# A criss-cross attention and whitening kernel: part of the row aggregation placed inside the value stage, v stores issued later, a split in twelve pieces

**Profile.** One profiled execution on the slowest core, in us unless ns is written; L12 is line 12 of the kernel. 1 busy time (PEld: TensorE's weight loads), 2 busy tenths in 40 slices (PEclk: granted clock), 3 DMA queues, 4 the chain that ended last, 5 costly groups with the idle time before them and its releaser, 6 DMA issues.

```text
span 5445.3 us, 97912 instructions
## 1 busy us (share of the span) xinstructions
PE 4735.9 (87%) x41538; PEld 3741.1 (69%) x41538; DVE 3159.6 (58%) x3927; ACT 2209.5 (41%) x2895; POOL 1362.2 (25%) x1067
## 2 busy tenths in 40 slices
PE   8987999789988998799989998899889997687776
PEld 5777777776778677777777677867777777543333
DVE  6645774567556754577457755675557645533333
ACT  3543355235523453335523552345333542233332
POOL 1640056003710263005500471026301550000000
PEclk9998999899998999799989998899989998799999
DMA  6579857995799668985799569966897579699999
GB/s 224 183 211 290 277 154 224 277 301 166 219 241 289 214 201 210 277 274 154 220 279 305 154 216 245 288 215 206 221 291 259 168 217 282 211 403 428 427 428 406
DMA packets 862336, 1395.92 MB, mean 256 GB/s; under 512 B 42544, under 2 KB 731216, under 8 KB 830160
## 3 DMA queue, kind: packets, MB, share of 16 engines
q1 hardware_dynamic: 647536, 898.83, 57.7%
q10 hardware_dynamic: 214368, 490.83, 24.2%
HBM read 898.21 MB, written 453.55 MB: 248 GB/s over the span
## 4 chain that ended last, share of the span: by engine, by line
PE 49%; DMA 29%; POOL 7%; ACT 6%; DVE 5%; SPq 2%; issue 2%; ACTq 0%; DVEq 0%
PE pair L919 17%; DMA att<-y_dram 10%; PE bank L950 9%; PE pair L993 8%; DMA vbuf<-v_dram 8%; DMA xs<-v_dram 7%; POOL xs L414 4%; PE misc L1013 3%; POOL pbuf L428 3%; ACT qk L521 3%; DVE qk L709 2%; DMA xt<-v_dram 2%; PE bank L1003 2%; ACT xs L475 2%; PE bank L942 2%
## 5 line engine op out<-in xcount | busy, mean ns | idle before, releaser
L919 PE MATMUL pair<-wv_hi,xs 128*128 128x512 f32 x4608 | 1571.2, 406 | 99.4 <-POOL xs L414 93.8
L414 POOL TENSOR_TENSOR xs<-xt,xs 128x512 fp32r<-128x512 f32 x576 | 884.9, 1537 | 3064.1 <-ACT xs L475 3063.5
L811 DVE SCALAR_TENSOR_TENSOR qk<-pair,cst,qk 128x768 f32<-128x768 f32 x768 | 781.4, 1018 | 729.3 <-PE pair L993 727.7
L919 PEld LDWEIGHTS pair<-wv_hi,xs 128*128 128x128 f32 x4608 | 880.0, 191 | 322.7 <-POOL xs L414 91.2
L919 PE MATMUL pair<-wv_lo,xs 128*128 128x512 f32 x2304 | 914.3, 397 | 0.0
L679 DVE SCALAR_TENSOR_TENSOR vbuf<-pair,cst,vbuf 128x512 f16<-128x512 f32 x576 | 405.4, 745 | 600.1 <-ACT vbuf L482 600.1
L475 ACT CAST xs<-xt 128x512 fp32r<-128x512 f32 x576 | 378.8, 659 | 782.1 <-PE pair L919 611.0
L609 ACT ACTIVATE ytr<-bank,cst 128x512 f16<-128x512 f32 x384 | 262.6, 686 | 1007.6 <-PE bank L1003 512.8
L993 PE MATMUL pair<-att,vbuf 96*128 96x96 f16 x6144 | 350.1, 222 | 179.2 <-DMA vbuf<-v_dram 178.1
L880 DVE TENSOR_SCALAR att<-pair,cst 128x384 f32<-128x384 f32 x384 | 237.3, 618 | 459.7 <-PE pair L1041 459.7
L950 PE MATMUL bank<-att,wqk 128*128 128x384 f32 x1536 | 500.4, 487 | 0.0
(11 more groups left out here) (138 smaller groups left out, 6439.6 us busy)
## 6 DMA issues: line engine op xcount, KB each, us to landing
att<-x SPq DMA_DIRECT2D x192, 768.0 KB, 6.3
xt<-x SPq DMA_DIRECT2D x288, 512.0 KB, 4.2
v_dram<-vbuf ACTq DMA_DIRECT2D x288, 512.0 KB, 5.2
qk<-x SPq DMA_DIRECT2D x192, 768.0 KB, 10.7
y_dram<-qk ACTq DMA_DIRECT2D x192, 768.0 KB, 8.4
out<-att ACTq DMA_DIRECT2D x128, 1152.0 KB, 18.7
att<-y_dram SPq DMA_DIRECT2D x120, 1152.0 KB, 18.1
xt<-v_dram SPq DMA_DIRECT2D x256, 384.0 KB, 9.2
```

What stands on the lines that cost most here:

```text
L414: pool.tensor_tensor(xs[:, q, 1, :, :], xt[:, t % 2, :, q::SUB], xs[:, q, 0, :, :].bitcast(F32), ALU.subtract).then_inc(xs_lo, 1)
L811: nc.vector.scalar_tensor_tensor(dst, part, v_down, dst, ALU.mult, ALU.add).then_inc(pair_free, 1)
L919: last = nc.tensor.matmul(pair[:, t % 2, q, :], lhs, rhs, start=i == 0, stop=i == len(terms) - 1)
```

**Timings so far.**

| what | value |
|---|---|
| time, median of 3 runs | 5433.53 us (5433.3 to 5444.62) |
| the profiled execution's own time | 5447.07 us |
| its span | 5445.3 us |
| PE busy | 4735.9 us, 87% of the span |
| DVE / ACT / POOL busy | 3159.6 / 2209.5 / 1362.2 us |
| moved by DMA | 1395.92 MB |
| granted clock, mean | 0.94 |

**Task.**

```python
q = einsum('nchw,oc->nohw', x, wq) + bq          # 64 channels
k = einsum('nchw,oc->nohw', x, wk) + bk          # 64 channels
v = einsum('nchw,oc->nohw', x, wv) + bv          # 512 channels
e_row = einsum('ncyx,ncyi->niyx', q, k)
e_col = where(diag, -1e30, einsum('ncyx,ncix->niyx', q, k))
a_row, a_col = split(softmax(concat([e_row, e_col], 1), 1))
out = einsum('niyx,ncyi->ncyx', a_row, v) + einsum('niyx,ncix->ncyx', a_col, v)
y = gamma * out + x
```

**Modification.** 18 of the 24 row groups of chunks 0 and 1 (10 of chunk 0, 8 of chunk 1) are loaded, multiplied and accumulated in tiles 25 to 34 of the value stage, one or two in a tile. They use one buffer of their own and one in the place of `ytr`, and the two PSUM banks of `misc`. The third stage then has 78 groups in place of 96, in a list; the transposes and products of chunk 0 come two blocks to a group. In the value stage, ACT issues the store of v tile t - 1 after the first cast of tile t + 1 instead of ahead of it, and the split of the columns of q and k is done in twelve pieces of 8 lines (ACT, then DVE) instead of six of 16, the first of each tile ahead of that store.

```diff
     PAIR_A = NT
-    PAIR_USES = PAIR_A + KC * 2 * NG
-    PAIR_READY = KC * 2 * NG
+    EARLY = {25: ((0, 0), (0, 1)), 26: ((0, 2), (0, 3)), 27: ((0, 4), (0, 5)), 28: ((0, 6), (0, 7)), 29: ((0, 8),),
+             30: ((1, 0), (1, 1)), 31: ((1, 2), (1, 3)), 32: ((1, 4), (1, 5)), 33: ((0, 9), (1, 6)), 34: ((1, 7),)}
+    EARLY_GROUPS = [group for t in sorted(EARLY) for group in EARLY[t]]
+    NE = len(EARLY_GROUPS)
+    GROUPS_LEFT = [(1, 8), (1, 9), (0, 10), (1, 10), (0, 11), (1, 11)]
+    GROUPS_LEFT += [(cc, a) for cc in range(2) for a in range(NG, 2 * NG)]
+    GROUPS_LEFT += [(cc, a) for cc in range(2, KC) for a in range(2 * NG)]
+    NA = len(GROUPS_LEFT)
+    DONE = [max(k for k, (c, a) in enumerate(GROUPS_LEFT) if c == cc) + 1 for cc in range(KC)]
+    assert sorted(EARLY_GROUPS + GROUPS_LEFT) == [(cc, a) for cc in range(KC) for a in range(2 * NG)]
+    PAIR_USES = PAIR_A + NA
+    PAIR_READY = NA
     LINES = 2 * NG
...
-    TURN_AT, GRAM_AT = 1, 4
     VS = 6
-    RES = {cc * 2 * NG + 3 * p + TURN_AT + 3 + VS: (cc + 1, p) for cc in range(1, KC - 1) for p in range(YP)}
-    assert GRAM_AT + NB <= 2 * NG and 2 * NG % VS == 0
+    TURNS = {DONE[0] + 1 + b // 2: ((0, b - b % 2), (0, b - b % 2 + 1)) for b in range(NB)}
+    PRODUCTS = {k + 2: blocks for k, blocks in TURNS.items()}
+    for cc in range(1, KC - 1):
+        TURNS.update({DONE[cc] + 1 + b: ((cc, b),) for b in range(NB)})
+        PRODUCTS.update({DONE[cc] + 4 + b: ((cc, b),) for b in range(NB)})
+    RES = {k + 1 + VS: (blocks[0][0] + 2, p) for p in range(YP) for k, blocks in TURNS.items()
+           if blocks[0][0] < KC - 2 and any(b == 3 * p + 2 for _, b in blocks)}
+    assert max(PRODUCTS) < NA and max(RES) < NA and NA % VS == 0 and max(EARLY) < NT
...
+        vearly = ctx.enter_context(nc.sbuf_tensor("vearly", [P, R * 2 * P], F16))
+        vin_early = [ytr[:, :, :, 0:2 * P].rearrange("p u s c -> p (u s) c"), vearly[:, :].rearrange("p (r c) -> p r c", r=R)]
...
+                def wait_rows_stored(g):
+                    for u in range(2):
+                        last = (3 * g + 2 - u) // 2
+                        sp.wait_ge(v_stored[u], n * (8 * NT) + (last * 16 + 32))
+
+                def load_early(j):
+                    cc, g = EARLY_GROUPS[j]
+                    if j >= 2:
+                        sp.wait_ge(early_ready, n * NE + (j - 1))
+                    wait_rows_stored(g)
+                    sp.dma_start(vin_early[j % 2][0:H, :, :], v_rows[n, cc, :, g * R:(g + 1) * R, :]).then_inc(early_loaded[j % 2], 16)
+
                 for t in range(X_AHEAD, NT):
                     sp.wait_ge(xs_lo, n * UNITS + (t - 1) * SUB)
                     load_x(t)
                     if 0 <= t - R_LOAD < 2 * YP:
                         load_residual(*divmod(t - R_LOAD, YP))
...
+                    for group in EARLY.get(t - 1, ()):
+                        load_early(EARLY_GROUPS.index(group))
+
+                def load_v(k):
+                    cc, a = GROUPS_LEFT[k]
+                    o, g = divmod(a, NG)
+                    if k >= VS:
+                        sp.wait_ge(pair_ready, n * PAIR_READY + (k - VS + 1))
+                    elif k == 2:
                         sp.wait_ge(unit_read, n * UNITS + (UNITS + 4))
-                    elif a == 4:
+                        wait_rows_stored(g)
+                    elif k == 4:
                         for u in range(2):
                             sp.wait_ge(v_stored[u], n * (8 * NT) + (8 * NT + 16))
-                    lines = (v_rows, v_cols)[g // NG][n, cc, :, g % NG * R:(g % NG + 1) * R, :]
-                    sp.dma_start(vin[a % VS][0:H, :, :], lines).then_inc(v_loaded[a % VS], 16)
+                    lines = (v_rows, v_cols)[o][n, cc, :, g * R:(g + 1) * R, :]
+                    sp.dma_start(vin[k % VS][0:H, :, :], lines).then_inc(v_loaded[k % VS], 16)
 
                 sp.wait_ge(xs_lo, n * UNITS + UNITS)
                 for u in range(2):
-                    sp.wait_ge(v_stored[u], n * (8 * NT) + (160 + 16))
-                for a in range(KC * 2 * NG):
-                    load_v(a)
-                    if a in RES:
-                        load_residual(*RES[a])
+                    sp.wait_ge(v_stored[u], n * (8 * NT) + (15 * 16 + 16))
+                for k in range(NA):
+                    load_v(k)
+                    if k in RES:
+                        load_residual(*RES[k])
...
-                def qk_part(i, o=0):
-                    if o == 1:
-                        act.wait_ge(lines_ready, n * LINES + (2 * i + 2))
-                    nc.scalar.activation(qk_piece(qk_hi, i), raw_piece(o, i), ACT.Identity, scale=qk_up).then_inc(qk_high, 1)
+                def qk_part(i):
+                    nc.scalar.activation(row_piece(qk_hi, i), row_piece(qk_raw, i), ACT.Identity, scale=qk_up).then_inc(qk_high, 1)
+
+                def qk_col_part(g):
+                    act.wait_ge(lines_ready, n * LINES + (g + 1))
+                    nc.scalar.activation(col_piece(qk_hi, g), raw_cols[:, g * R:(g + 1) * R, :],
+                                         ACT.Identity, scale=qk_up).then_inc(qk_high, 1)
 
...
                     if late is not None:
                         exponentials(late + 1)
+                    if 0 <= c < QP:
+                        qk_col_part(2 * c)
+                    if t + 1 < NT:
+                        high_part(t + 1, 0)
                     store_v(t - 1)
                     if t == S_TILE:
                         act.wait_ge(shift_done, n * 2 + 2)
                         nc.scalar.activation(shifted, shifted, ACT.Exp, scale=e_down[0:H, :]).then_inc(shift_exp, 1)
                     if t - E_FIRST < 2:
                         qk_part(t - E_FIRST + 4)
-                    if t + 1 < NT:
-                        high_part(t + 1, 0)
                     if e is not None:
                         exponentials(e)
...
-                        qk_part(c, 1)
+                        qk_col_part(2 * c + 1)
...
+                def qk_col_rest(g):
+                    dve.wait_ge(qk_high, n * (QP + NG) + (QP + g + 1))
+                    nc.vector.scalar_tensor_tensor(col_piece(qk_lo, g), raw_cols[:, g * R:(g + 1) * R, :], qk_up,
+                                                   col_piece(qk_hi, g), ALU.mult, ALU.subtract).then_inc(qk_low, 1)
...
+                def accumulate_early(j):
+                    cc, g = EARLY_GROUPS[j]
+                    dve.wait_ge(biased, n * BIASED + (cc * YP + g * YP // NG + 1))
+                    dve.wait_ge(early_ready, n * NE + (j + 1))
+                    dst = acc4[:, cc, g * R:(g + 1) * R, :]
+                    nc.vector.scalar_tensor_tensor(dst, early_lines, v_down, dst, ALU.mult, ALU.add).then_inc(early_free, 1)
...
-                        qk_rest(t - C_SPLIT, 1)
+                        qk_col_rest(2 * (t - C_SPLIT))
+                        qk_col_rest(2 * (t - C_SPLIT) + 1)
...
-                    for v in (-2, -1, 0, 1):
+                    for v in (-2, -1):
                         if 0 <= i + v < NTR:
                             turned_low(i + v)
+                    for group in EARLY.get(t - 1, ())[1:]:
+                        accumulate_early(EARLY_GROUPS.index(group))
+                    for v in (0, 1):
+                        if 0 <= i + v < NTR:
+                            turned_low(i + v)
+                    for group in EARLY.get(t, ())[:1]:
+                        accumulate_early(EARLY_GROUPS.index(group))
...
+                def aggregate_early(j):
+                    cc, g = EARLY_GROUPS[j]
+                    pe.wait_ge(bank_free, n * BANK_USES + (g * R // RT + R // RT + 2))
+                    pe.wait_ge(early_loaded[j % 2], n * (NE // 2 * 16) + (j // 2 + 1) * 16)
+                    pe.wait_ge(early_free, n * NE + (j + 1))
+                    for r in range(R):
+                        for i, (vh, ah) in enumerate(((1, 0), (0, 1), (0, 0))):
+                            last = nc.tensor.matmul(early_lines[:, r, :], vin_early[j % 2][0:H, r, vh * P:(vh + 1) * P],
+                                                    att_parts[:, g * R + r, ah, :], start=i == 0, stop=i == 2)
+                    last.then_inc(early_ready, 1)
...
+                        for group in EARLY.get(t, ())[q:q + 1]:
+                            aggregate_early(EARLY_GROUPS.index(group))
...
-                for a in range(2 * NG):
-                    aggregate(0, a)
-                for cc in range(1, KC):
-                    for a in range(2 * NG):
-                        aggregate(cc, a)
-                        if 0 <= a - TURN_AT < NB:
-                            turn(cc - 1, a - TURN_AT)
-                        if 0 <= a - GRAM_AT < NB:
-                            products(cc - 1, a - GRAM_AT)
+                for k in range(NA):
+                    aggregate(k)
+                    if k < DONE[1]:
+                        for cc, b in PRODUCTS.get(k, ()):
```

(67 more changed lines are left out.)

**Outcome.** New time over old: 0.9687, so faster.

| | before | after |
|---|---|---|
| time, median | 5434.86 us (4 runs) | 5265.68 us (5252.14 to 5283.47, 4 runs) |
| ratio, 95% interval | | 0.9687 [0.9656, 0.9718] |
| the profiled execution: own time, span | 5447.07, 5445.3 us | 5265.14, 5263.1 us |

The changed kernel is 169 us faster. The forecast was 5323 us, between 5215 and 5425 us: the direction and the range held, and the gain was half as large again as the 110 us forecast.

The account below looks back on a forecast made before the run. DMA was taken to bound the third stage and PE the tiles receiving early groups. Terms -31 + 26 - 10 gave -15 us per image, -120 us for eight, shaded to -110 us: 5323 us, 8 in 10 between 5215 and 5425 us.

Parts of the forecast that it names:

- The limits of the two stages: DMA engines limit the third stage (share 1.07 and 1.02); PE limits the tiles taking early groups, 111.03 of 116 us.
- The strongest way to the other side: Value stage: early loads compete, a group costs 3 us; +13 us per image, about 5537 us; chance of slower 0.11.
- The term of the third stage: Third stage: 18 loads of 393 KB removed at 1.59 us each, 28.5 us, taken as 31 us less per image.
- a more even feed: Third stage: some unevenness of the feed should go too, raising the saving from 28.5 to 31 us per image.
- The term of the value stage: Value stage: 18 groups of 24 matmuls at 57 ns add 24.7 us of PE, with waits 26 us per image.
- The split of the columns: Value stage tiles splitting q and k columns: halves let ACT and DVE overlap, saving 10 us per image.
- the even sharing: Column split in the value stage: six tiles should lose about 1.7 us each.
- the overlap that was forecast: Column split: with halves and ACT not held by the v store, DVE's idle 2.41 and 4.28 us should shrink.
- The sum: Whole kernel: -31 + 26 - 10 = -15 us per image, -120 us for eight images.
- The shading: Whole kernel: -120 us cut to -110 us because the two large terms nearly cancel, giving 5323 us.

**Why the prediction was right in its direction and short in its size.**

The main cause is that 18 row groups per image left a stage limited by DMA, where they cost 33.2 us, for one limited by PE, where they cost 17.5 us. Moved alone, without the other two parts of the change, they took the kernel to 0.9787 of its time, and with the whole change but the 18 groups left at the head of the third stage, that stage took 224.4 us, as before (224.7 us).

**The limits of the two stages: right.** The prediction had taken DMA for the limit of the third stage and PE for that of the tiles that receive the groups. Cutting 7/8 of the matmuls of 18 row groups in the third stage took 2.7 us of it, cutting 7/8 of their loads 19.2 us. In the tiles, cutting 7/8 of the loads of 16 of the 18 early groups changed 98.8 us to 98.2 us. The strongest way to the other side, in which the early loads compete with the others and a group costs 3 us, did not come about: two groups lengthened their tile by 1.66 us.

**The term of the third stage: near in size, its working only in part right.** It was put at -31 us per image and was -33.2 us, 1.84 us a group. The prediction priced a load by its bytes, at the 248 GB/s read in the first part of the stage, 1.59 us and 28.5 us for 18, and added 2.5 us for a more even feed, with no row for the figure. But these are loads of rows, made of packets of 512 bytes, and they cost more than that mean rate: with the groups moved, the packets of 512 bytes took 34.9 us less of the 16 DMA engines' time, 1.94 us a load, where a load of columns, in packets of 4096 bytes, takes 1.46 us. The DMA engines stayed full (share 1.04 before, 1.02 after), so nearly all of it came off the stage. So the term came near for another reason than the one given, which is in part luck.

Making a group cheap is worth less than taking it away. With 7/8 of the loads and of the matmuls of 18 row groups cut, but the groups left in their places, the stage lost 24.4 us, and the DMA share sank to 0.98. The eighth that these groups kept may explain 3 to 4 us of the gap of 8.8 us; the other 5 us or so were not taken apart. It is not the accumulations (with them shrunk as well the stage took 202.4 us, against 200.3 us without) nor the new order. Six of the 18 groups cut were not among those moved, and no run cuts just the moved ones.

**The term of the value stage: the step that failed.** "18 cost 24.7 us of PE", rounded to +26 us, was +17.5 us, and this 8.5 us per image is the largest error of the sum. The price of 57 ns a matmul was the mean busy time of a matmul in the third stage, where PE runs part of the time at 1.2 GHz: at a granted clock of 0.50 a group takes 1.92 us there. It also counts modelled ends that overlap the next work: at full clock 24 matmuls are busy 1.18 us, 49 ns each, and take 1.00 us from start to start. In the tiles of the value stage the granted clock is 1.00 before and after, and a group takes 1.00 us, so 18 take 18.0 us. A tile with two of them went from 7.57 to 9.23 us, 1.66 us more: the 2.0 us of PE less the 0.36 us that PE had waited for POOL in each of these tiles. The first early group waits in six of eight images, for 0.74 to 2.29 us, and its tile takes 2.9 us more on average; the other tiles with two groups take 1.6 to 1.9 us more.

**The split of the columns: right in kind, too large.** The prediction gave six tiles 1.7 us each, 10 us. The value stage lost 5.8 us between tiles 5 and 12 and 1.5 us beside them. The time from tile to tile, in us, means of images 2 to 8:

| from tile | 5 | 6 | 7 | 8 | 9 | 10 | 11 |
|---|---|---|---|---|---|---|---|
| before | 8.83 | 10.32 | 8.97 | 7.97 | 8.88 | 8.14 | 7.64 |
| after | 8.33 | 9.71 | 8.37 | 8.23 | 5.52 | 6.55 | 8.28 |

What failed here is the even sharing. Nearly all was gained at tiles 9 and 10. After the change the intervals from tiles 5, 6 and 11, which also hold energies, are PE work without a gap, so no more could come off them. From tiles 7 and 8 PE is still idle for 2.1 and 2.8 us. Of the 5.8 us, 3.6 us are idle time of PE (9.3 us before, 5.7 us after); the other 2.1 us are busy time of the same 312 matmuls. Before, the granted clock was 0.78 and 0.84 in the intervals from tiles 7 and 9; after, only the one from tile 8 is as low, 0.83.

DVE's timeline at tiles 8 and 9 shows the overlap that was forecast, the column pieces (128x768) waiting 0.64 and 0.21 us for ACT; in the kernel before, a long piece waited 2.41 and 4.28 us:

```profile
1281.77 1.59 DVE L757 SCALAR_TENSOR_TENSOR qk<-att,cst,qk 128x768 f16<-128x768 f32 x1
1284.00 1.77 DVE L757 SCALAR_TENSOR_TENSOR qk<-att,cst,qk 128x768 f16<-128x768 f32 x1 [0.64 <-ACT qk L560]
1288.12 1.41 DVE L722 SCALAR_TENSOR_TENSOR vbuf<-pair,cst,vbuf 128x512 f16<-128x512 f32 x2 [2.35 <-ACT vbuf L519]
1289.74 1.66 DVE L757 SCALAR_TENSOR_TENSOR qk<-att,cst,qk 128x768 f16<-128x768 f32 x1 [0.21 <-ACT qk L560]
```

What PE itself waits for in these tiles is POOL, which makes the low part of x after ACT's cast. Two pieces of POOL and the wait of PE at tile 9 before, then the piece of POOL at tile 9 after, behind which PE does not wait:

```profile
1336.90 3.46 POOL L414 TENSOR_TENSOR xs<-xt,xs 128x512 fp32r<-128x512 f32 x1 [2.31 <-ACT xs L475]
1341.80 1.31 POOL L414 TENSOR_TENSOR xs<-xt,xs 128x512 fp32r<-128x512 f32 x1 [1.44 <-ACT xs L475]
1340.41 0.50 PE L919 MATMUL pair<-wv_hi,xs 128*128 128x512 f32 x1 [2.67 <-POOL xs L414]
...
1287.15 1.30 POOL L451 TENSOR_TENSOR xs<-xt,xs 128x512 fp32r<-128x512 f32 x1 [2.68 <-ACT xs L512]
```

The prediction did not look at POOL. A piece of POOL that runs beside none of DVE's pieces of the split takes 1.31 us on average; one that runs beside them took 3.32 us before (42 of 98 in these tiles, with 2.21 us of overlap) and 2.00 us after (64 of 98, with 1.23 us of overlap). So the shorter pieces may help in two ways, by ACT and DVE overlapping and by POOL taking less time; no run separates the two.

The later v store alone, in the kernel before, took it to 0.9964 [0.9948, 0.9980] of its time; with the short pieces it was 0.9921 [0.9904, 0.9938].

**The sum.** Forecast -31 + 26 - 10 = -15 us per image, shaded to -14; measured -33.2 + 17.5 - 7.3 = -23 us by stretches, -22.3 us by the period. The errors are 2.2 us in the third stage and 8.5 us in the value stage, which made the gain larger than forecast, and 2.7 us in the split, which made it smaller. The shading, made because the two large terms nearly cancel, went the wrong way.

**What to carry to other kernels.**

When work moves from a stage that waits for DMA to one that keeps PE busy, price it twice, each time from the stage in question: where it is taken away, by the time that the DMA engines spend on just these loads, as the size of their packets matters; where it is put, by start-to-start times at that stage's granted clock. A mean over all matmuls of a shape mixes two clocks and counts the overlapped end. And a gain in a chain of tiles stops at the next limit of each tile, so it is to be worked out tile by tile.

**What the runs showed of the hardware.**

The same 24 matmuls of 96 columns took 1.92 us per group at a granted clock of 0.50, where PE had been waiting for loads, and 1.00 us at 1.00, between the v products.

In the third stage of the kernel before a packet of 512 bytes took a DMA engine 41 ns and one of 4096 bytes 243 ns, so a load of 384 KB took 1.95 us of the 16 engines' time in the first form and 1.46 us in the second.

Cutting 7/8 of the matmuls of 18 groups per image lowered the granted clock of the third stage from 0.83 to 0.87 before to 0.78 to 0.83: the stage, limited by DMA, gained only 2.7 us, and PE did the rest of its work at the lower level for a larger part of the time.

POOL's subtraction of 128x512 elements took 1.31 us where it did not overlap DVE's split of q and k, and 3.32 us on average where it overlapped a piece of 128x1536 elements, for 2.21 us.
